# Moving record rows to ScalarE and the last pair's values to another bank in the last batch of a gated cross-attention and expert kernel

### Which function is being tuned?

```python
x = x + tanh(g_xattn) * attention(layernorm(x), ctx)   # 16 heads of 64, rope on k, scores clipped to +-11
xf = layernorm(x)
logits = xf @ wr + br
topk_vals, topk_idx = top_k(logits, 2);  gates = softmax(topk_vals)
h = gelu(xf @ w1[e] + b1[e]);  y = h @ w2[e] + b2[e]    # for the chosen experts e
out = sum_k gates * (y_sel - c_sel + c_sum)             # c = gelu(b1) @ w2 + b2
x = x + tanh(g_ffn) * out
```

### What does the change do?

ScalarE normalises the record rows as scale times row plus bias, the bias (minus mean times scale) made by GpSimd; rows 4 to 7 in steps 4 to 7 of the batch, rows 0 to 3 in steps 22 and 23. The gates move from step 13 to step 16, owners from 19 to 20, biases from 20 to 23. The last pair's values go to bank `tr` and the first slots' transposes to `kv`. The ten pieces have other buffers, six in place of five, and piece 0 is loaded in the direct unit. The low parts of pieces are made right after the sums.

```diff
-        LOADS_AT = ((1, 2), (3, 4), (5,), (6, 7), (), (8,), (9,), ())
-        ROUNDS_AT = ((0,), (1, 2), (3, 4), (5,), (6,), (7,), (8,), (9,))
+        LOADS_AT = ((0, 1, 2), (3, 4), (5,), (6, 7), (9,), (8,), (), ())
+        ROUNDS_AT = ((), (0, 1), (2, 3), (4,), (5,), (6,), (7, 8), (9,))
-        RAW_OF = (0, 1, 2, 3, 4, 0, 1, 2, 0, 1)
+        RAW_OF = (1, 2, 0, 3, 4, 1, 2, 0, 1, 5)
+            spare = more[:].rearrange("p t d -> p (t d)")[:, 0:1024]
+        def out_bank(b, p):
+            return tr if b == B - 1 and p == PAIRS - 1 else pv
+        def slot_bank(k):
+            return tr if k else kv
...
-                    load_piece(0, expert[0])
...
                 if piece == 0:
+                    sp.wait_ge(den_ready, B * PAIRS - 2)
+                if piece == 2:
                     sp.wait_ge(r_biased, 1)
-                if piece == 1:
-                    sp.wait_ge(den_ready, B * PAIRS - 2)
+                if piece == 9:
+                    sp.wait_ge(scattered[2], 16 * 8)
...
+                if lo == 0:
+                    pool.wait_ge(f_rstd, 1)
+                    g.tensor_tensor(f_neg, f_mv[:, 0:hi, 0], f_rs[:, 1, 0:hi], ALU.mult).then_inc(neg_mean, 1)
+                    pool.wait_ge(neg_mean, 1)
+                    g.tensor_scalar(f_neg, f_neg, -1.0, None, ALU.mult).then_inc(neg_mean, 1)
...
-                    rows_scale(0, EARLY)
+                if b == B - 1 and i == 1:
+                    rows_scale(0, 2 * NT)
...
+            def row_out(j):
+
+                if j == NT:
+                    act.wait_ge(neg_mean, 2)
+                    act.wait_ge(c_tr, B * ST)
+                if j == 0:
+                    act.wait_ge(scattered[0], 16 * 8)
+                a.activation(scatter_row(j)[:, 0:D], xacc[:, j, :], ACT.Identity, scale=f_rs[:, 1, j:j + 1],
+                             bias=f_neg[:, j:j + 1]).then_inc(rows_out, 1)
...
+                if b == B - 1 and NT <= i < 2 * NT:
+                    row_out(i)
+                if last and i in (SCATTER + 6, SCATTER + 7):
+                    row_out(2 * (i - SCATTER - 6))
+                    row_out(2 * (i - SCATTER - 6) + 1)
...
-                v.tensor_tensor(recip[:], pv[:], recip[:], ALU.mult).then_inc(o_norm, 1)
+                v.tensor_tensor(recip[:], out_bank(b, p)[:], recip[:], ALU.mult).then_inc(o_norm, 1)
...
                 sums(b, u, s, 1)
+                if is_direct(b, u) and 0 < s < STEPS - 1:
+                    for piece in ROUNDS_AT[s - 1]:
+                        piece_low(piece)
...
-                if last and i == R_RANK + 2:
-                    last_gates(0, EARLY)
                 if last and i == R_RANK + 3:
                     route_full()
                 if last and i == R_RANK + 4:
                     route_slots()
+                if last and i == SCATTER:
+                    last_gates(0, EARLY)
                     records(2 * NT)
-                if last and i in (SCATTER + 1, SCATTER + 2):
-                    rows_again(NT + 2 * (i - SCATTER - 1))
-                    if i == SCATTER + 2:
-                        records(NT)
-                if last and i == SCATTER + 3:
+                    records(NT)
+                if last and i == SCATTER + 4:
                     route_owners()
-                if last and i == SCATTER + 4:
+                if last and i == SCATTER + 6:
+                    records(0)
+                if last and i == SCATTER + 7:
                     route_biases()
-                if last and i in (SCATTER + 6, SCATTER + 7):
-                    rows_again(2 * (i - SCATTER - 6))
-                    if i == SCATTER + 7:
-                        records(0)
...
-                if c == 0:
+                if c == 0 and out_bank(b, p) is tr:
+                    pe.wait_ge(k_ready, B * BS)
+                elif c == 0:
 
                     wait(pe, o_norm, pair_no(b, p))
...
-                    pe.wait_ge(k_ready, B * BS)
+                    pe.wait_ge(den_turned, B * PAIRS - 1)
                     slots_turn(0)
...
+                if n == 1:
+                    pe.wait_ge(o_norm, B * PAIRS)
-                if job + 1 < JOBS and m == 0:
+                if job + 1 < JOBS and m == (0 if job else 1):
```

### What does the profiler show before the change?

One profiled execution on the slowest core, in us unless ns is written; L12 is line 12 of the kernel. 1 busy time (PEld: TensorE's weight loads), 2 busy tenths in 40 slices (PEclk: granted clock), 3 DMA queues, 4 the chain that ended last, 5 costly groups with the idle time before them and its releaser, 6 DMA issues.

```text
span 1137.0 us, 22328 instructions
## 1 busy us (share of the span) xinstructions
PE 1078.4 (95%) x7949; PEld 718.2 (63%) x7949; DVE 951.9 (84%) x1772; ACT 653.4 (57%) x1259; POOL 536.8 (47%) x551
## 2 busy tenths in 40 slices
PE   5799999999999999999999999999999998899995
PEld 4455555656565555556555555655445998899994
DVE  6698899898989989898999989879976757777675
ACT  4555557655555765454566655544556666577662
POOL 6433376333427634342654334417641655656661
PEclk9999999999999999999999999989999999899998
DMA  6100000000000000000000000601264342565344
GB/s 167 52 10 11 19 25 24 15 12 13 10 20 21 28 11 11 19 11 20 19 29 10 11 10 10 201 1 39 71 202 141 120 141 85 171 193 181 113 143 146
DMA packets 59188, 72.04 MB, mean 63 GB/s; under 512 B 11580, under 2 KB 52168, under 8 KB 59081
## 3 DMA queue, kind: packets, MB, share of 16 engines
q1 hardware_dynamic: 54840, 61.30, 17.5%
q0 software_dynamic: 3360, 8.53, 2.0%
q10 hardware_dynamic: 880, 0.79, 0.2%
HBM read 54.84 MB, written 16.54 MB: 63 GB/s over the span
## 4 chain that ended last, share of the span: by engine, by line
PE 74%; DVE 13%; issue 4%; POOL 3%; ACT 2%; DMA 2%; SPq 0%; DVEq 0%; POOLq 0%
PE pv L1808 17%; PE sc L1794 14%; PE kv L1739 5%; PE kv L1741 5%; PE kv L1740 5%; PE sc L1739 4%; PE sc L1740 4%; PE sc L1741 4%; PE tr L1780 3%; PE mi L1739 2%; PE mi L1818 2%; PE mi L1740 2%; PE mi L1741 2%; DVE acc L1167 2%; DVE prob L1152 2%
## 5 line engine op out<-in xcount | busy, mean ns | idle before, releaser
L926 ACT ACTIVATE prob<-sc 128x1024 f32<-128x1024 f32 x256 | 249.4, 1029 | 203.4 <-PE sc L1794 200.8
L711 POOL TENSOR_TENSOR rot_s<-k_raw,sinb 128x256 f32<-128x256 f32 x128 | 110.8, 866 | 383.9 <-ACT k_raw L871 383.8
L1808 PE MATMUL pv<-prob,val 128*32 128x512 f32 x2048 | 247.9, 602 | 3.0 <-DVE recip L1186 3.0
L1152 DVE TENSOR_SCALAR prob<-prob 128x1024 f32<-128x1024 f32 x256 | 181.3, 721 | 48.1 <-ACT prob L926 47.0
L1794 PE MATMUL sc<-q_hid,w2all 64*128 64x512 f32 x1536 | 214.1, 411 | 0.0
L1794 PEld LDWEIGHTS sc<-q_hid,w2all 64*128 64x128 f32 x1536 | 135.7, 186 | 100.4 <-issue 56.2
L1167 DVE TENSOR_TENSOR acc<-acc,prob 128x1024 f32<-128x1024 f32 x120 | 178.2, 1505 | 0.0
L715 POOL TENSOR_TENSOR rot_c<-rot_c,rot_s 128x256 f32<-128x256 f32 x128 | 111.8, 874 | 41.6 <-DVE rot_c L1141 27.0
L1808 PEld LDWEIGHTS pv<-prob,val 128*32 128x32 f32 x2048 | 56.9, 110 | 113.4 <-issue 92.1
L1739 PE MATMUL kv<-w2all,acts 128*128 128x512 f32 x256 | 115.2, 450 | 6.6 <-DVE rot_c L1141 5.3
L1741 PE MATMUL kv<-w2all,acts 128*128 128x512 f32 x256 | 103.5, 404 | 0.0
(11 more groups left out here) (306 smaller groups left out, 2372.8 us busy)
## 6 DMA issues: line engine op xcount, KB each, us to landing
prob<-in_L_ffn_w SPq DMA_DIRECT2D x17, 1024.0 KB, 5.4
slots_x<-lat_r SPq DMA_DIRECT2D x1, 5016.0 KB, 18.7
rows<-slots_x SPq DMA_DIRECT2D x19, 264.0 KB, 5.0
rows<-in_ctx SPq DMA_DIRECT2D x32, 128.0 KB, 2.1
w_raw<-in_L_xattn_Wq SPq DMA_DIRECT2D x16, 256.0 KB, 2.8
w_raw<-in_L_xattn_Wo SPq DMA_DIRECT2D x64, 64.0 KB
acc<-in_L_ffn_w SPq DMA_DIRECT2D x16, 256.0 KB, 5.1
acc<-in_L_ffn_w SPq DMA_DIRECT2D x5, 512.0 KB, 5.2
```

The costliest lines, as they stand in the source:

```text
L711: g.tensor_tensor(rot_s[:].rearrange("p (h a c) -> p h a c", h=4, a=2), kh[:, :, ::-1, :], sinb[:, t].unsqueeze(1).to_broadcast([P, 4, 2, ...
L926: a.activation(prob[:, s % 2, i, :], sc[i][:], ACT.Exp, scale=DH ** -0.5).then_inc(exp_done[i], 1)
L1152: v.tensor_scalar(prob[:, s % 2, i, :], prob[:, s % 2, i, :], EXP_LOW, EXP_HIGH, ALU.max, ALU.min).then_inc(clamped[i], 1)
L1808: last = mm(pv[g * 32:(g + 1) * 32, :], val[:, u % 2, 2 * c + i, at:at + 32], prob[:, s % 2, i, h * N:(h + 1) * N], start=c == 0 and i == ...
```

### How fast was the old version?

| | |
|---|---|
| median of 3 runs | 1143.57 us (1140.17 to 1144.3) |
| profiled execution | 1138.58 us, span 1137.0 us |
| TensorE busy | 1078.4 us, 95% of the span |
| VectorE busy | 951.9 us, 84% |
| ScalarE busy | 653.4 us, 57% |
| GpSimd busy | 536.8 us, 47% |
| granted TensorE clock, mean | 0.985 |

### What was predicted before the run?

The prediction took TensorE to set the pace, with gaps where another engine ends last; 1.5 + 1.5 + 4 = 7 us off 1143.6 gave 1136.5 us, with 1129.5 to 1142 us holding it 8 times in 10.

### What happened to the run time?

The edit hardly moved the run time (-0.35%).

The changed kernel takes 1138.49 us (median of 18 runs, 1134.87 to 1143.15), the kernel before 1142.57 us (18 runs, 1137.8 to 1149.74). The ratio is 0.9965, with a 95% interval of 0.9952 to 0.9979: 4.1 us faster, where 1136.5 us was forecast.

A forecast was written before the change was run, and what follows sets the result against it.

The forecast's parts named there:

- The bank: Last pair's value matmuls, about 853 us: a free bank removes TensorE's 2.30 us wait and most slow matmuls, about 4 us.
- two full stretches of VectorE: 763 to 791 and 803 to 822 us: VectorE nearly always busy, TensorE idle; less VectorE work gains 1.5 us in each.
- first stretch: 763 to 791 us: TensorE idles 3.25 us, VectorE busy 27.2 of 27.8 us; 1.5 us to be gained.
- The gates move to a step with slack: Moving the gates (1.2 us) should let VectorE enter the crowded steps earlier; no separate gain was given.
- GpSimd's two steps at the first scatters: 775 to 789 us: two scatters and two rotation halves fill GpSimd, which holds these steps; a limit that remains.
- The 2.40 us ahead of the first expert output: At 874 us: a wait that hangs on the last denominators and stays at 2.40 us.
- The rival: Direct unit's first steps: ScalarE waits for later piece loads, 3 us lost in each, about 1146 us; slower: chance 0.06.
- second stretch: 803 to 822 us: TensorE idles 2.4 us, VectorE busy 18.97 of 19 us; 1.5 us to be gained.

### Why the prediction held in its range, and where its sum failed

The forecast was 7 us, 4 from the last pair's bank and 1.5 from each of two stretches in which VectorE is full. 4.1 us came (1138.5 us, where 1136.5 us was forecast), and the main cause is the bank: put alone into the kernel before it gave a ratio of 0.9966 (3.9 us, between 2.3 and 5.5), and the changed kernel without it measured 1.0002 (0.9986 to 1.0017). The forecast gave a chance of 0.60 to more than 0.5%; 0.35% came. The time lies only 2.0 us off, and part of that is luck: the sum started from 1143.6 us (7 off that is 1136.6), and the kernel before took 1142.6 us in the 18 runs beside the changed one.

- **The bank, about 4 us for a wait and the slow matmuls after it: the mechanism was right, the size held partly by chance.** With the bank free TensorE no longer waits for VectorE to normalise the pair before. That wait stands in all five traces of kernels with the old bank (2.30 us in the kernel before, 2.30 to 2.79 us in the others) and in none of the three with the free one. The slow matmuls behind it stand in two of the five: the sixteen for the values took 3.52 and 3.41 us there, and 1.92 us in the other three. From the scores of this step to the next it is 8.96 and 8.76 us with slow matmuls, 7.26 to 7.75 us without, and 4.89 us with the free bank, so that the bank gives 2.4 to 4.1 us by trace; the forecast counted the slow matmuls in full, from one trace. The granted clock from 850 to 858 us was 0.79 before, a mean of the two levels 1.2 and 2.4 GHz after the idle time, and is 1.00 in the changed kernel from 844 to 852 us. The Trainium skill has the same two states on its page "TensorE: Matmul & The Clock Gate", Part 1: half rate when TensorE has been idle and full rate when it has been busy. The trace agrees with 3.52 against 1.92 us; in the three other traces the wait was not followed by a fall.
- **1.5 us in each of two full stretches of VectorE: this step failed.** The parts other than the bank together gave 0.0 us, within about 2 us either way, in place of 3. In the first stretch TensorE's idle time stayed (3.25 us before, 3.17 us after), as the waits that went were replaced by a new one of 2.33 us. In the second the idle time of 2.4 us is gone, and the last step before the direct unit fell from 8.41 us (7.27 us where its clock was 1.00, with only the gates moved) to 4.93 us. But the two steps behind it grew, from 5.91 and 5.91 us to 6.49 and 7.16 us: the first because VectorE, busy with the biases just before, holds TensorE for 0.53 us there. In the kernel before the biases lay earlier, at 803 to 805 us, and VectorE held TensorE for 0.65 us behind them. So a wait for VectorE that went in one step came back in part in a later one. Normalising the rows on ScalarE, put alone into the kernel before, measured 0.9982 (0.9965 to 0.9999), 2.1 us with an interval that all but reaches nothing.
- **"The gates move to a step with slack": wrong as to the waits; what it cost is not shown.** VectorE had slack there, but the first scatter needs the records, and the records need the gates. GpSimd waits 2.47 us for them, its rotation comes after the two scatters, and TensorE waits for that 2.33 us where it waited 1.12 us before. With the gates alone moved both waits appear, and the time leans to 1.001 (0.9995 to 1.0025); with the gates put back into the changed kernel TensorE waits 1.14 us, and the ratio is 0.9944 (0.9922 to 0.9965) against 0.9965 for the change as it is. The two ratios point the same way, and neither is clear of nothing. By the traces the four steps from the slots to the first scatters are only 0.4 us shorter with the gates put back, as the step of the slots is 0.9 us shorter where the gates come later. The price is higher where the clock falls around the wait: that step takes 10.50 us at a granted clock of 0.84 with the gates alone moved, and 9.04 us at 1.00 in the change as it is. The prediction had seen that GpSimd holds these steps, and didn't ask what releases GpSimd.
- **GpSimd's two steps at the first scatters stay as a limit: half right.** The first keeps its wait for the rotation (1.12 us before, 1.14 us in the changed kernel with the gates put back, 2.33 us in the change as it is). The second lost its 0.49 us: it takes 6.61 us in place of 7.18, and 6.63 us with the rows alone on ScalarE.
- **The 2.40 us ahead of the first expert output stay: right**, 2.40 us in the changed kernel too.
- **The rival (ScalarE waiting for later pieces, 3 us in each of the first steps of the direct unit, 1146 us): wrong in size.** The second of these steps grew from 5.91 to 7.16 us, and with the pieces alone to 6.76 us; the pieces alone measured 0.9998 (0.9983 to 1.0013). In the changed kernel ScalarE had done its rounding there 2.57 us before the exponentials began, so it was not the rounding that held it; what it waited for the profile doesn't show.

The four parts measured alone (bank 0.9966, rows 0.9982, gates 1.001, pieces 0.9998) multiply to 0.9956, and the change as a whole has 0.9965, with 0.9956 inside its interval. The later owners and biases are in no product, as they were not run alone.

The 5.4 us that the changed kernel's trace loses among the expert jobs (268.3 us to the end, against 262.9) need not be the change's: with the gates alone moved, all expert code being that of the kernel before, it was 269.5 us, and in the five other traces of experiments it was 268.6 to 271.7 us. The one trace of the kernel before is the odd one. For the same reason the 9.1 us that the changed kernel is ahead at the first expert output in one pair of traces can't be taken as its gain, all the less as the granted clock from 700 us to there was 0.96 in one and 1.00 in the other; the span of the trace with the bank alone was 1143.6 us, although its median time was 1139.6 us.

What stays open is why the parts outside the bank measure nothing. With the clock at 1.00 the traces show about 1.8 us of gain in the steps named above (0.3 us at the first scatters, 1.0 us in two earlier steps of the second stretch and 1.7 us over its last step and the one behind, less 1.2 us in the step after that); this is at the edge of what the runs allow.

### What carries over to other kernels?

A wait of the engine that sets the pace, for the emptying of a bank that it could avoid, is a sure term: its length can be read off, and it was paid back. The slow matmuls after it are not, as they came in two of five traces. Work taken off a full engine pays only where that engine ends last and as far as the next steps don't wait for it instead, and work moved to a later step must first be followed forward: who waits for its result, and what stands behind that in the waiting engine's queue. Before a difference between two traces is explained, a kernel that leaves the stretch alone has to show that the stretch doesn't vary by itself.

### What did the runs show of the hardware that was not expected?

The same expert jobs take different times in different executions, and it is four jobs that differ. From one slot's low part to that of four jobs later, on the timeline of VectorE of the kernel before, then of the changed kernel, then of the kernel before with the gates alone moved:

```profile
949.76 0.68 DVE L1583 TENSOR_TENSOR acts<-tr,acts 128x512 fp32r<-128x512 f32 x1
...
1005.22 0.69 DVE L1583 TENSOR_TENSOR acts<-tr,acts 128x512 fp32r<-128x512 f32 x1 [0.42 <-ACT acts L940]
```

```profile
940.95 0.68 DVE L1609 TENSOR_TENSOR acts<-tr,acts 128x512 fp32r<-128x512 f32 x1
950.76 0.48 DVE L1664 TENSOR_SCALAR q_hid<-kv,rot_c 128x256 fp32r<-128x256 f32 x1 [2.40 <-issue]
...
1001.26 0.69 DVE L1609 TENSOR_TENSOR acts<-tr,acts 128x512 fp32r<-128x512 f32 x1 [0.42 <-ACT acts L971]
```

```profile
948.97 0.68 DVE L1583 TENSOR_TENSOR acts<-tr,acts 128x512 fp32r<-128x512 f32 x1
...
1010.14 0.69 DVE L1583 TENSOR_TENSOR acts<-tr,acts 128x512 fp32r<-128x512 f32 x1 [0.42 <-ACT acts L940]
```

That is 55.5, 60.3 and 61.2 us, while the time from the last line to the end is 131.8, 132.0 and 132.6 us. In the middle one VectorE stands idle for 2.40 us with no releaser that the profile shows ("issue"), and ScalarE begins its work on the same tile only at 950.28 us, although by their rows the matmuls that fill it end at 947.94 us. The same idle time of VectorE, 2.29 to 2.46 us, stands in the traces of all six experiments (in one of them put down to ScalarE) and not in that of the kernel before; no run here shows what causes it.

A wait does not always cost the clock. In the kernel before, 2.30 us of waiting were followed by slow matmuls (3.52 us for sixteen), and with the gates alone moved 2.31 us by 3.41 us; with the bank undone in the changed kernel the wait at the same place was 2.79 us, the sixteen took 1.92 us, and the granted clock of the stretch was 1.00. The slow stretch is therefore not a fixed part of the price of such a wait: the wait alone is sure, and the clock comes on top in some executions.

Much of what separates two executions of one kernel goes with the granted clock. Over 30 runs of the kernel before, its mean lay between 0.979 and 0.988, and the spans ranged from 1144.9 us (at 0.979) to 1138.5 us (at 0.988); a line through the 30 gives, as an estimate, 0.8 us for each 0.001.
